# Reading four block offsets with one register load, on SyncE and on TensorE, in a mixture-of-experts kernel

## The chip, the cores and the metric

The kernel runs on one core of one Trainium2 chip. The metric is the device time of one execution in microseconds (us); the time of a kernel is the median of several runs.

## The reference

The input is a batch of 8 sequences of 256 tokens of 128 features. Three layers follow each other:

```python
x = x + 0.5 * ffn_layer(layernorm(x), ...)
x = x + attention_layer(layernorm(x), ...)
x = x + 0.5 * ffn_layer(layernorm(x), ...)
```

`ffn_layer` has an attention of its own and then a mixture of 32 experts, of which each token takes the best 4. With `h2` the normalised tokens (2048 of them) this second half is:

```python
glogits = h2 @ gate_w + gate_b
topv, topi = jax.lax.top_k(glogits, 4)
gw = jax.nn.softmax(topv, axis=-1)
combine = zeros((N, 32)).at[arange(N)[:, None], topi].add(gw)
def body(acc, we):
    wu, wd, ce = we                       # 128 x 256, 128 x 128, one weight for each token
    ug = h2 @ wu
    u, g = ug[:, :128], ug[:, 128:]
    return acc + ce[:, None] * (silu(g) * u @ wd), None
```

The change lies in this part, which the kernel runs twice, once for each `ffn_layer`.

## The kernel before

Each token's row is written four times into the DRAM tensor `routed`, once for each chosen expert, in a region of that expert. GpSimd does this with indirect transfers (L1645) during the attention. When all rows are there, the expert stage, `experts(number)` on each engine, begins. Its first steps compute a plan: the rows of an expert are cut into blocks of 128, at most 96 blocks in all (`NBLOCKS`), and VectorE writes for each block the number of its first row in `routed` (`block_rows`, L1339) and the offset of its expert's weights in SBUF (`block_w`, L1333). Both are rows of 96 whole numbers in SBUF, known only at run time, so an engine that needs one must load it into a register.

The blocks are worked in 24 groups (`NGROUPS`) of 4 (`GROUP`). The weights of all experts lie in SBUF (`weights`, 384 numbers per expert and partition: 256 for the first product, 128 for the second). For each group g:

- SyncE loads four row offsets into registers (`sp.value_load`, L705), waits from g = 7 on until the row slot is free again (L709; `XSLOTS` = 7), and issues four transfers of 128 rows from `routed` to `rows_in` (L711). In the profile `rows_in` is named qT, since it lies in that tensor's space; eT, eh and their kin are named prob, `ey` is yraw, `weights` is shared.
- TensorE transposes the four blocks (`turn_rows`, L958), ScalarE copies them to SBUF (`copy_x`, L1515), TensorE multiplies by the first weights (`ups`, L968), ScalarE applies silu (`silu`, L1524), VectorE multiplies (`gated`, L1348), TensorE transposes (`turn_h`, L979), VectorE copies (`copy_h`, L1355), TensorE multiplies by the second weights (`downs`, L987), VectorE weighs the rows (`weigh_rows`, L1364).
- GpSimd scatters the four results to their answers in DRAM with four indirect transfers (L1698). There are four slots for results (`YSLOTS`).

The order of TensorE's work is written out by hand in a loop over g: `turn_rows(g + 2)`, `ups(g + 1)`, `turn_h(g)`, `downs(g - 1)`. Ahead of the loop stand the offsets of groups 0 and 1, `turn_rows(0)`, `turn_rows(1)` and `ups(0)`. So the first `downs`, that of group 0, comes behind `turn_rows(3)` and `ups(2)`. The four weight offsets of group g + 2 are loaded one by one with `pe.value_load` (`offset`, L951): two inside `ups(g + 1)`, behind its first and its third product by number (b = 1 and b = 3), one between `ups` and `turn_h`, one between `turn_h` and `downs`.

The profile marks them with a q behind the engine's name (SPq, PEldq) and doesn't count them as busy time of the engine. An address worked out from a register, as for `weights[:, bass.ds(at[b], ...)]`, makes a further FUSED_REGOPS ahead of the matmul or transfer.

Of the kernel before, what the change touches and what calls it, by code (L numbers as in the profile page):

```python
# [25 lines left out]
P = 128  # L26
# [9 lines left out]
E, TOPK, DFF = 32, 4, 128  # L36
# [8 lines left out]
GROUP = 4  # L45
# [4 lines left out]
XROWS = E * PITCH + P  # L50
# [3 lines left out]
EW = 2 * DFF + D  # L54
# [310 lines left out]
def build(nc, x, table, masks, ffn_w, mid_w, columns, rows, w_up, w_down, out):  # L365
# [4 lines left out]
    with ExitStack() as ctx:  # L370
        def sb(name, shape, dt=F32):
            return ctx.enter_context(nc.sbuf_tensor(name, shape, dt))
# [100 lines left out]
        block_rows = sb("block_rows", [P, NBLOCKS], I32)  # L473
        block_w = sb("block_w", [P, NBLOCKS], I32)
# [134 lines left out]
        def _(sp):  # L609
# [86 lines left out]
            def experts(number):  # L696
                S = moe[number]
                L = layers[2 * number]
                sp.wait_ge(pads_zero, 16)
                sp.wait_ge(*S.at("plan_step", 4))  # L700
                for n in range(4):
                    sp.wait_ge(*L.signals.at(f"sent{n}", BATCH * 32))

                for g in range(NGROUPS):
                    rows = [sp.value_load(block_rows[0:1, GROUP * g + b:GROUP * g + b + 1], min_val=0,  # L705
                                          max_val=XROWS - P) for b in range(GROUP)]
                    if g >= XSLOTS:
                        old = g - XSLOTS
                        sp.wait_ge(*S.at(f"y_sent{old % YSLOTS}", 16 * GROUP * (old // YSLOTS + 1)))  # L709
                    for b, at in enumerate(rows):  # L710
                        sp.dma_start(rows_in[:, g % XSLOTS, b, :], routed[bass.ds(at, P), :])\  # L711
                            .then_inc(S[f"x_loaded{g % XSLOTS}"], 16)
                for n in range(YSLOTS):
                    sp.wait_ge(*S.at(f"y_sent{n}", 16 * GROUP * (NGROUPS // YSLOTS)))

            sp.wait_ge(cleared, 1)
            program(sp, attention, experts)
            for b in range(BATCH):
                sp.dma_start(last_answers[:, 2 * b:2 * b + 2, :], answers.rearrange("(t p k) d -> p t (k d)", p=P, k=TOPK)[:, 2 * b:2 * b + 2, :])\
# [9 lines left out]
        def _(pe):  # L729
# [199 lines left out]
            def experts(number):  # L929
                S = moe[number]  # L930
                ones = tb[0:E, T_ONE:T_ONE + P]

                L = layers[2 * number]
                pe.wait_ge(*L.signals.at("pick_ready", TILES))
                pe.wait_ge(*L.signals.at("picked", TILES - 1))
                pe.wait_ge(*L.signals.at("place_step", 3 * TILES))
                pe.matmul(ps[0:E, BANK_XT, 0:TILES], picked[:, :], mk[:, B_ONE:B_ONE + TILES], start=True, stop=False)
                pe.matmul(ps[0:E, BANK_XT, 0:TILES], earlier[:, :], mk[:, B_ONE:B_ONE + TILES],
                          start=False, stop=True).then_inc(S["count_full"], 1)
                pe.wait_ge(*S.at("nb_step", 3))  # L940
                pe.matmul(ps[0:E, BANK_HT, 0:NBLOCKS], mk[0:E, B_UPTO:B_UPTO + E], nb[:, 0:NBLOCKS],
                          start=True, stop=True).then_inc(S["end_full"], 1)
                pe.wait_ge(*S.at("end_step", 4))
                pe.matmul(ps[:, BANK_Y, 0:2 * NBLOCKS], ones, chosen[:, :, :].rearrange("e a b -> e (a b)"),
                          start=True, stop=True).then_inc(S["plan_full"], 1)
                pe.wait_ge(*S.at("plan_step", 4))
                pe.wait_ge(*S.at("w_loaded", 16 * E))

                def offset(g, b):
                    c = GROUP * g + b  # L950
                    return pe.value_load(block_w[0:1, c:c + 1], min_val=0, max_val=(E - 1) * EW)  # L951

                def turn_rows(g):
                    pe.wait_ge(*S.at(f"x_loaded{g % XSLOTS}", 16 * GROUP * (g // XSLOTS + 1)))
                    if g >= 1:
                        pe.wait_ge(*S.at("xT_ready", g))
                    for b in range(GROUP):
                        last = pe.transpose(ps[:, BANK_XT, b * P:(b + 1) * P], rows_in[:, g % XSLOTS, b, 0:D], ident)  # L958
                    last.then_inc(S["x_full"], 1)

                def ups(g, at, ahead):

                    pe.wait_ge(*S.at("xT_ready", g + 1))
                    if g >= 2:
                        pe.wait_ge(*S.at("h_ready", g - 1))
                    for b in range(GROUP):
                        to = ps[:, BANK_UP + 2 * (g % 2) + b // 2, 256 * (b % 2):256 * (b % 2) + 256]
                        last = pe.matmul(to, eT[:, g % 2, b, :], weights[:, bass.ds(at[b], 2 * DFF)],  # L968
                                         start=True, stop=True)
                        if ahead is not None and b in (1, 3):  # L970
                            ahead.append(offset(g + 1, b // 2))
                    last.then_inc(S["up_full"], 1)

                def turn_h(g):
                    pe.wait_ge(*S.at("h_ready", g + 1))
                    if g >= 1:
                        pe.wait_ge(*S.at("hT_ready", g))
                    for b in range(GROUP):
                        last = pe.transpose(ps[:, BANK_HT, b * P:(b + 1) * P], eh[:, g % 2, b, :], ident)  # L979
                    last.then_inc(S["h_full"], 1)  # L980

                def downs(g, at):
                    pe.wait_ge(*S.at("hT_ready", g + 1))
                    if g >= 2:
                        pe.wait_ge(*S.at("y_ready", g - 1))
                    for b in range(GROUP):
                        last = pe.matmul(ps[:, BANK_Y + g % 2, b * P:(b + 1) * P], ehT[:, g % 2, b, :],  # L987
                                         weights[:, bass.ds(at[b] + 2 * DFF, D)], start=True, stop=True)
                    last.then_inc(S["y_full"], 1)

                at = {g: [offset(g, b) for b in range(GROUP)] for g in range(2)}
                turn_rows(0)
                turn_rows(1)
                ups(0, at[0], None)
                for g in range(NGROUPS + 1):
                    more = g + 2 < NGROUPS
                    if more:
                        turn_rows(g + 2)
                        at[g + 2] = []
                    if g + 1 < NGROUPS:  # L1000
                        ups(g + 1, at[g + 1], at[g + 2] if more else None)
                    if more:
                        at[g + 2].append(offset(g + 2, 2))
                    if g < NGROUPS:
                        turn_h(g)
                    if more:
                        at[g + 2].append(offset(g + 2, 3))
                    if g >= 1:
                        downs(g - 1, at[g - 1])

            program(pe, attention, experts)

# [738 lines left out]
```

## Time and profile before

| | us |
|---|---|
| median of 3 runs | 1281.7 |
| lowest and highest | 1280.55, 1283.63 |
| the profiled execution, its own time | 1278.44 |
| its span in the trace | 1276.3 |
| TensorE matmul busy | 1016.5 (80%) |
| VectorE busy | 824.4 (65%) |
| GpSimd busy | 602.8 (47%) |
| ScalarE busy | 560.2 (44%) |

The span runs from the first to the last instruction of the program in the trace; all positions in the text (391.95 and the like) are us from its start. The busy shares are averages over the whole run. The two expert stages are stretches in which other limits hold than in the attention layers: their transfers of rows start at 369.0 and at 1110.0, and their last scatters at 513.9 and 1254.3.

### The profile page before, as it was taken

How to read it: one execution, taken by the hardware profiler on the slowest of the kernel's cores; microseconds unless marked ns; L12 is line 12 of the kernel's file. 1: busy time of each engine (PE TensorE's matmuls, PEld its weight loads, DVE VectorE, ACT ScalarE, POOL GpSimd, SP SyncE). 2: the span in 40 equal slices, each digit the busy share in tenths (PEclk: the TensorE clock that was granted, in tenths of full speed). 3: DMA queues.
4: the chain of work that ended last, by engine and by line, in shares of the span. 5: the costliest groups of instructions: out<-in, count | busy, mean ns of one | idle time of the engine just before them, and what ended most of it. 6: DMA issues, size and time to landing. Idle time of an engine off the chain costs nothing.

```text
span 1276.3 us, 25295 instructions
## 1 busy us (share of the span) xinstructions
PE 1016.5 (80%) x7773; PEld 730.2 (57%) x7834; DVE 824.4 (65%) x2020; ACT 560.2 (44%) x2140; POOL 602.8 (47%) x762
## 2 busy tenths in 40 slices
PE   2799999998738884399999988999999988288760
PEld 1576666676526663255555555776676665166550
DVE  4788888986414333377777778888898865234334
ACT  0456655556412220155555554565555565032210
POOL 1424555654335777422233332245565544537772
PEclk9899999999959998699999999999999999699985
DMA  8122222110013331100000001122231100133324
GB/s 258 50 90 73 86 85 91 58 56 20 18 49 91 99 100 30 59 26 17 17 17 2 2 34 51 59 89 76 91 107 55 49 25 19 42 86 94 95 58 165
DMA packets 86239, 82.53 MB, mean 65 GB/s; under 512 B 15951, under 2 KB 66792, under 8 KB 86112
## 3 DMA queue, kind: packets, MB, share of 16 engines
q1 hardware_dynamic: 69376, 60.61, 15.8%
q0 software_dynamic: 10240, 17.35, 4.1%
q10 hardware_dynamic: 6496, 2.95, 0.9%
q8 instruction: 69, 1.13, 0.4%
q14 instruction: 58, 0.48, 0.1%
HBM read 39.22 MB, written 24.91 MB: 50 GB/s over the span
## 4 chain that ended last, share of the span: by engine, by line
PE 58%; DVE 12%; issue 10%; POOL 8%; SPq 4%; DMA 4%; ACT 4%; POOLq 0%; DVEq 0%
PE ps L873 10%; PE ps L828 7%; PE ps L890 7%; PE ps L758 6%; PE ps L855 6%; POOL answers L1698 5%; PE ps L792 4%; PE ps L780 3%; PE ps L820 3%; ACT prob L1428 2%; SPq L711 2%; PE ps L968 2%; DVE shift L1146 2%; SPq L705 2%; PE ps L901 2%
## 5 line engine op out<-in xcount | busy, mean ns | idle before, releaser
L1428 ACT ACTIVATE prob<-ps,shift 128x128 f32<-128x128 f32 (+1 forms) x768 | 312.4, 421 | 123.4 <-DVE shift L1146 122.6
L1698 POOL DMA_INDIRECT answers<-yraw,qT x192 | 187.9, 978 | 111.3 <-DVE yraw L1364 58.8
L1146 DVE TENSOR_REDUCE shift<-ps 128x4 f32<-128x512 f32 (+1 forms) x192 | 182.6, 951 | 51.2 <-PE ps L828 24.3
L873 PE MATMUL ps<-tb,prob 128*128 128x128 f32 x1152 | 171.0, 284 | 0.1
L1151 DVE COPY pT<-ps 128x512 f32<-128x512 f32 x192 | 131.7, 686 | 44.4 <-PE ps L873 44.2
L873 PEld LDWEIGHTS ps<-tb,prob 128*128 128x128 f32 x1152 | 123.2, 142 | 63.9 <-issue 60.6
L1428 ACT ACTIVATION_READ_ACCUMULATOR prob<-ps,shift 128x1 f32 x768 | 158.5, 206 | 0.0
L1645 POOL DMA_INDIRECT routed<-row_out,row_at x128 | 129.2, 1009 | 25.8 <-issue 22.8
L890 PE MATMUL ps<-pT,v 128*64 128x256 f32 x768 | 111.6, 396 | 11.6 <-issue 8.9
L828 PE MATMUL ps<-keyT,qT 64*128 64x256 f32 (+1 forms) x1024 | 119.4, 352 | 0.0
L1457 ACT ACTIVATE yraw<-ps 128x256 f32<-128x256 f32 x128 | 49.2, 384 | 154.7 <-PE ps L890 154.7
L855 PE MATMUL ps<-shared,mid_q 128*128 128x256 f32 (+1 forms) x256 | 107.4, 515 | 2.0 <-POOL shared L1583 1.2
L828 PEld LDWEIGHTS ps<-keyT,qT 64*128 64x128 f32 x1024 | 78.4, 188 | 40.5 <-issue 32.1
L1515 ACT ACTIVATE prob<-ps,col 128x512 f32<-128x512 f32 x48 | 33.0, 687 | 153.2 <-PE ps L958 153.2
L1355 DVE COPY prob<-ps 128x512 f32<-128x512 f32 x48 | 33.2, 691 | 102.5 <-PE ps L979 102.5
L968 PE MATMUL ps<-shared,prob 128*128 x384 | 95.6, 394 | 0.0
L1567 POOL TENSOR_TENSOR qT<-rot_a,swapped 128x512 f32<-128x512 f32 x64 | 81.3, 1274 | 26.7 <-issue 13.9
L758 PE MATMUL ps<-xT,wf 128*128 128x256 f32 x320 | 86.1, 396 | 4.0 <-ACT xT L1418 2.9
L1093 DVE SCALAR_TENSOR_TENSOR rot_b<-ps,bias_col,tb 128x256 f32<-128x256 f32 x160 | 69.7, 477 | 26.1 <-PE ps L758 20.7
L1597 POOL TENSOR_TENSOR rstd<-powers,minus_half 128x4 f32<-128x4 f32 (+1 forms) x24 | 22.2, 927 | 119.4 <-DVE powers L1058 72.0
L968 PEld LDWEIGHTS ps<-shared,prob 128*128 128x128 f32 x384 | 72.3, 199 | 8.9
L890 PEld LDWEIGHTS ps<-pT,v 128*64 128x64 f32 x768 | 46.2, 136 | 49.6 <-issue 29.5
(155 smaller groups left out, 1758.5 us busy)
## 6 DMA issues: line engine op xcount, KB each, us to landing
swapped<-rot_b SPq DMA_DIRECT2D x160, 128.0 KB, 2.1
qT<-routed SPq DMA_DIRECT2D x192, 68.0 KB, 1.9
shared<-in_w_up SPq DMA_DIRECT2D x32, 256.0 KB, 3.2
shared<-in_w_down SPq DMA_DIRECT2D x32, 128.0 KB, 2.8
swapped<-answers SPq DMA_DIRECT2D x8, 512.0 KB, 3.7
shared<-answers SPq DMA_DIRECT2D x8, 512.0 KB, 6.8
answers<-yraw,qT POOLq DMA_INDIRECT x192
routed<-nothing ACTq DMA_DIRECT2D x1, 2244.0 KB, 10.4
```

Of the source, the lines that this page charges most:

```text
L758: last = pe.matmul(misc[:, n * T:(n + 1) * T], w[:, 0:P], xT[:, :], start=True, stop=True)
L828: last = pe.matmul(ps[:, bank + side, T * n:T * n + keys(lt)], qT[rows, j, 2 * g + n, q0:q0 + P], keyT[rows, j, g // 2, 0:keys(lt)], start ...
L855: last = pe.matmul(to, q, heads, start=behind, stop=not behind and n == 1)
L873: last = pe.transpose(ps[:, BANK_SIDE + bank, h * P:(h + 1) * P], prob[:, s % 4, h, c * P:(c + 1) * P], ident)
L890: last = pe.matmul(y[DH * side:DH * side + DH, 0:2 * P], v[:, j, c, at:at + DH], pT[:, s % 2, c, 2 * P * side:2 * P * side + 2 * P], start ...
L968: last = pe.matmul(to, eT[:, g % 2, b, :], weights[:, bass.ds(at[b], 2 * DFF)], start=True, stop=True)
L1146: dve.tensor_reduce(shift[:, lt % 2, 4 * g:4 * g + 4], score_view(L, s, lt), AX.X, ALU.max, negate=True)\
L1151: dve.tensor_copy(pT[:, s % 2, 0, :], ps[:, BANK_SIDE + L.turned[k, s][0][0], :]).then_inc(S["pT_ready"], 1)
L1428: last = act.activation(prob[:, s % 4, h, 0:keys(lt)], score_view(L, s, lt)[:, h, :], ACT.Exp, bias=shift[:, lt % 2, one:one + 1], accum_o ...
L1567: pool.tensor_tensor(to.rearrange("p n t -> p (n t)"), rot_a[:, r % RING, :], swapped[:, r % RING, :], ALU.add)\
L1645: pool.indirect_dma_start(routed, bass.IndirectOffsetOnAxis(row_at[:, lt, n:n + 1], 0), row_out[:, lt, n, :], None).then_inc(S[f"sent{lt}" ...
L1698: pool.indirect_dma_start(answers, bass.IndirectOffsetOnAxis(rows_in[:, g % XSLOTS, b, R_ID:R_ID + 1].bitcast(U32), 0), ey[:, g % YSLOTS, ...
```

## The change

On SyncE, four `value_load` of one element each become one call that loads four neighbouring elements of `block_rows` into four registers. On TensorE the same is done with `block_w`, and the place changes: the four offsets of group g + 2 are no longer loaded at four places but together, behind `ups(g + 1)` and ahead of `turn_h(g)`. The bounds stay as they are.

```diff
+                def row_offsets(g):
+                    _, values = nc.values_load_multi_w_load_instructions(
+                        block_rows[0:1, GROUP * g:GROUP * (g + 1)], engines=(mybir.EngineType.SP,), min_val=0,
+                        max_val=XROWS - P)
+                    return values
+
                 for g in range(NGROUPS):
-                    rows = [sp.value_load(block_rows[0:1, GROUP * g + b:GROUP * g + b + 1], min_val=0,
-                                          max_val=XROWS - P) for b in range(GROUP)]
+                    rows = row_offsets(g)
...
-                def offset(g, b):
-                    c = GROUP * g + b
-                    return pe.value_load(block_w[0:1, c:c + 1], min_val=0, max_val=(E - 1) * EW)
+                def offsets(g):
+                    _, values = nc.values_load_multi_w_load_instructions(
+                        block_w[0:1, GROUP * g:GROUP * (g + 1)], engines=(mybir.EngineType.PE,), min_val=0, max_val=(E - 1) * EW)
+                    return values
...
-                def ups(g, at, ahead):
+                def ups(g, at):
...
-                        if ahead is not None and b in (1, 3):
-                            ahead.append(offset(g + 1, b // 2))
...
-                at = {g: [offset(g, b) for b in range(GROUP)] for g in range(2)}
+                at = {g: offsets(g) for g in range(2)}
                 turn_rows(0)
                 turn_rows(1)
-                ups(0, at[0], None)
+                ups(0, at[0])
                 for g in range(NGROUPS + 1):
                     more = g + 2 < NGROUPS
                     if more:
                         turn_rows(g + 2)
-                        at[g + 2] = []
                     if g + 1 < NGROUPS:
-                        ups(g + 1, at[g + 1], at[g + 2] if more else None)
+                        ups(g + 1, at[g + 1])
                     if more:
-                        at[g + 2].append(offset(g + 2, 2))
+                        at[g + 2] = offsets(g + 2)
                     if g < NGROUPS:
                         turn_h(g)
-                    if more:
-                        at[g + 2].append(offset(g + 2, 3))
                     if g >= 1:
                         downs(g - 1, at[g - 1])
```

## Rows read from the trace of the kernel before

**Rows 1.** Waits, GpSimd, whole span: who waited for whom, us in total, times, longest

```profile
POOL answers L1698 <- DVE yraw L1364: 58.8, 20, 27.0
POOL answers L1698 <- issue: 52.4, 172, 0.3
```

**Rows 2.** Timeline of GpSimd (last scatter of stage one), and the chain behind it

```profile
513.88 0.98 POOL L1698 DMA_INDIRECT answers<-yraw,qT  x1 [0.30 <-issue]
...
513.88 2.08 DMA answers<-yraw,qT
```

**Rows 3.** L705, L951 (two stretches) and L711: duration ns min/median/max, first and last start

```profile
L705 SPq TENSOR_LOAD <-block_rows x192: 260/267/489, 366.3 to 1220.4; - x192
L705 SPq FUSED_REGOPS  x192: 147/152/184, 366.9 to 1220.7; - x192
...
L951 PEldq TENSOR_LOAD <-block_w x7: 295/301/312, 362.5 to 366.4; - x7
...
L951 PEldq TENSOR_LOAD <-block_w x4: 296/298/309, 386.2 to 388.5; - x4
...
L711 SPq MOVE qT<-routed x192: 29/29/39, 369.0 to 1222.6; - x192
```

**Rows 4.** Chain of waits on SyncE's queue, group 1 of stage one: start, us, what

```profile
371.03 0.27 SPq L705
371.33 0.15 SPq L705
...
373.39 0.33 SPq L711
...
375.32 0.27 SPq L705
```

**Rows 5.** Timeline, start of stage one: start, us, engine, line, operation [idle before <-releaser]

```profile
376.86 1.11 PE L958 MATMUL ps<-tb,qT 128*128 128x128 f32 x4 [3.08 <-DMA qT<-routed]
...
377.77 3.62 PE L968 MATMUL ps<-shared,prob 128*128 x8
...
381.49 1.01 PE L958 MATMUL ps<-tb,qT 128*128 128x128 f32 x4
...
384.07 0.60 PE L979 MATMUL ps<-tb,prob 128*128 128x128 f32 x4
...
385.84 0.66 PE L958 MATMUL ps<-tb,qT 128*128 128x128 f32 x4 [1.17 <-DMA qT<-routed]
...
389.27 1.15 PE L987 MATMUL ps<-shared,prob 128*128 x8 [0.17 <-issue]
...
391.95 0.99 POOL L1698 DMA_INDIRECT answers<-yraw,qT  x1 [27.03 <-DVE yraw L1364]
```

**Rows 6.** Chain of waits, TensorE, a group late in stage two

```profile
1217.06 0.44 PE ps L958 x4
...
1219.66 1.07 PE ps L987 x8
1220.73 0.44 PE ps L958 x4
```

**Rows 7.** Timeline, TensorE, start of stage two

```profile
1122.00 1.10 PE L958 MATMUL ps<-tb,qT 128*128 128x128 f32 x4
...
1124.67 0.60 PE L979 MATMUL ps<-tb,prob 128*128 128x128 f32 x4
...
1126.35 0.66 PE L958 MATMUL ps<-tb,qT 128*128 128x128 f32 x4 [1.09 <-DMA qT<-routed]
...
1129.75 1.15 PE L987 MATMUL ps<-shared,prob 128*128 x8
```

**Rows 8.** Timeline, VectorE, the last weighing of stage one

```profile
496.88 0.69 DVE L1364 SCALAR_TENSOR_TENSOR yraw<-ps,qT 128x512 f32<-128x512 f32 x1 [0.44 <-PE ps L987]
```

**Rows 9.** Windows: stretch, length, busy us (instructions) of five engines, PEclk, DMA share, GB/s

```profile
372.00:382.00 10.00, 6.15 (x19) 4.49 (x20) 0.00 (x0) 3.23 (x4) 0.00 (x0) 0.50 0.24 58
...
442.00:452.00 10.00, 6.99 (x40) 5.29 (x39) 3.27 (x5) 2.26 (x4) 7.83 (x8) 1.00 0.34 91
```

## The prediction

> **What bounds the kernel now.** I read the waits first, because the change touches only SyncE's and TensorE's streams in the two expert stages. GpSimd's scatter of the answers (L1698) has two kinds of idle time in the whole run [rows 1]: 52.4 us in 172 pieces of 0.3 us between one scatter and the next, and 58.8 us behind the weighing on VectorE, of which one piece is 27.0 us. So GpSimd waits once, for the first result, and then runs without a break. The timeline shows it: the first scatter of stage one starts at 391.95 [rows 5], the last at 513.88 [rows 2], and 95 steps between them make 1.283 us each, a scatter of 0.98 and a gap of 0.30. The chain goes on from there: the last scatter lands 2.08 us after its start [rows 2], and the next layer's fetch waits for that. A group of four blocks therefore costs GpSimd 5.13 us, and the expert stage ends 122 us after its first scatter, whatever the other engines do, as long as they stay ahead. They do: the last weighing of stage one starts at 496.88 [rows 8], 17 us before the last scatter. What can be won is the start, and it counts once in each of the two stages.
>
> The start is a chain on SyncE and TensorE. One offset costs SyncE a load of 0.267, a bounds check (fused register operations, 0.152) and a short assertion [rows 3]. With the gaps, four offsets fill 371.03 to 373.24 (the first transfer at 373.39 less the 0.15 that every transfer needs ahead of it), 2.21 us or 0.55 each; the four transfers then take until 375.32, 2.08 us [rows 4]. TensorE's timeline shows what these 4.29 us a group do [rows 5]: the transposes of group 1 wait 3.08 us for their rows, those of group 3 wait 1.17 us. The first `downs` (L987, 389.27) stands behind the transposes of group 3 (385.84) in TensorE's order, and the first scatter behind that.
>
> **SyncE's part.** A single load starts at 371.03 and its check at 371.33 [rows 4], so a load with its gap is 0.30 us. Three of four go: 0.90 us less a group. The checks stay, four in a row, since each value keeps its bounds. The price of a load into four registers is in no row. Below: no dearer than a load into one, 0.27; nothing excludes that. Above: every register is paid as a load of its own, 4 x 0.27 = 1.07. I take 0.03 for each further register, by the MOVE of 0.029 that writes one register on the same queue [rows 3], because a load's 0.27 is nearly ten times that, which I take for the way to memory and back, made once: this is the choice on which the sum rests. Saved are 0.90 - 0.09 = 0.81 us a group. Rows of group n then come (n + 1) x 0.81 earlier: 1.62 for group 1, 2.43 for group 2, 3.24 for group 3.
>
> The Trainium skill ("Runtime: NRT & Kernel Launch", Instruction fetch mechanics) speaks against this: it puts a register load at about 200 ns per register even in bulk. That would make a four-register load 0.80 us, and by that estimate the sum below would be 3.4 us and the time 1278.3. Single loads of 0.26 to 0.31 here are near its figure; no row has a bulk one.
>
> **TensorE's start.** The transposes of group 1 move from 376.86 to 375.24, and `ups(0)` behind them ends 1.6 us earlier, near 379.8; group 2's rows are there by then, so its transposes move only from 381.49 to about 379.8, by 1.7, as the matmuls from 372 to 382 run at a granted clock of 0.50, 1.2 GHz [rows 9], and nothing says that this ends sooner. `turn_h(0)` (384.07 before [rows 5], and four transposes in a row take 0.44 [rows 6]) ends near 382.8; group 3's rows are there at 382.6. So group 3's transposes start near 382.8 instead of 385.84: 3.0 us gained, TensorE's share of the limit now as large as SyncE's.
>
> **TensorE's offsets.** Before, four single loads per group: two sit inside `ups` and two in the holes behind `ups` and `turn_h` (four loads from 386.2 to 388.5 [rows 3]). Now one load with four checks stands between `ups` and `turn_h`. A step of single loads is 0.65 us (362.5 to 366.4 in six steps [rows 3]), of which the load is 0.30, load and gap by my share of the gaps 0.36, and check and assertion 0.29; the new piece is 0.36 + 0.09 + 4 x 0.29 = 1.6 us. The queue reaches it some 0.6 us after the transposes' start (the old first load at 386.2 had two address operations still behind it), leaves it at 2.2, and `ups` keeps the array busy to 2.2 after the start as well (0.44 to 0.49 of transposes, 1.73 of `ups`). It is hidden behind `ups`; if that cover were gone it would cost its 1.6 us once per group, against the 5.13 of GpSimd. The holes go: in the old trace 385.84 to 389.27 is 3.43 us from transposes to `downs` [rows 5], while in the one stretch where the queue was ahead of the array the same distance is 1217.06 to 1219.66, 2.60 us [rows 6]; after a wait it is some 0.05 more. Gained at the first `downs`: 3.43 - 2.65 = 0.78. Between groups the period can fall from 4.5 to 3.7 us [rows 6], which buys nothing further: GpSimd needs 5.13. The first two groups' offsets are read while TensorE waits for rows, worth nothing. `gated(1)`, `copy_h(0)` and ScalarE's `silu` move with `ups` and were ready before their users.
>
> **Sum.** Stage one: 3.0 + 0.8 = 3.8 us. Stage two: group 3's transposes stood at 1126.35 after a wait of 1.09 and `downs` at 1129.75 [rows 7]; group 2's had no wait (1122.00) and gain 1.6, so `turn_h(0)` (1124.67 and 0.44) ends near 1123.5, where group 3's rows are there already (1123.1): group 3 starts 2.85 earlier; with 3.40 - 2.65 = 0.75 it makes 3.6. The steps after the first scatter are GpSimd's and don't change. Later loads of SyncE are hidden by its wait for free row slots from the eighth group on. Total 7.4 us, from 1278.44 (the profiled execution: span 1276.3 and 2.1 around it) to 1271.0. The median of the runs shown, 1281.7, lies 3.3 higher; what I forecast is a median, 1281.7 - 7.4 = **1274.3**. About 0.2%, 2.6 us, is what a measurement of this kernel can tell from no change.
>
> **Rivals.**
> A, the load is paid per register. One load is 1.07 on SyncE; a group's offsets take 1.07 + 0.03 + 4 x 0.255 = 2.12 instead of 2.21, so group 3 comes 0.36 earlier. On TensorE the piece is 1.20 + 0.06 + 1.16 = 2.42 and ends 3.0 after the transposes, `turn_h` is 0.5 later and `downs`, with no second hole, 0.2 later. Together 0.15 earlier a stage: 1281.4, no change. The same holds if the call should turn out to issue four loads. For it: nothing in the rows shows a bulk load. Against: the ratio of 0.27 to 0.03. 13%, shared with prices between. The Trainium skill's rule above, at this trace's price of a load, is this rival.
>
> B, slower: the four-register load is dearer than four loads. It decides from 1.16 us for the load on SyncE (1.16 + 0.03 + 1.02 = 2.21) and 1.0 on TensorE. At four times the longest load in the trace (0.49), 1.96: each group 0.80 later, 3.2 at group 3; TensorE's piece 3.2, `turn_h` 1.3 and `downs` 0.9 later; 4.1 a stage, 8.2 together: 1289.9. Against: the 0.49 is one load of 192, whose median is 0.267 [rows 3]. 4%.
>
> C, the clock. With its holes closed TensorE has a longer pause per group of GpSimd's. If the granted clock fell to 0.50 there (`ups(0)` took 3.62 us at that clock [rows 5], against 1.73 in [rows 6] where it was higher), a group of 3.7 would take about 7.4, 2.3 over the pace, and the lead of some 12 us (the last weighing of [rows 8] against the last group's first scatter, three steps before 513.88) would be gone in six groups; ten more would cost 23 us a stage, 1320 in all. Against: from 442 to 452 TensorE was busy for 6.99 of 10 us and the clock stayed 1.00 [rows 9], and the work per 5.13 us is the same as before. 2%.
>
> D, more is gained: a load of four at 0.27 exactly. SyncE saves 0.09 more a group, 0.2 at group 1, on which TensorE's start hangs: 0.4 us in all, 1273.9. Part of the main case.
>
> **The numbers.** Main case 81%, A 13%, B 4%, C 2%. The main case with the bounds of the load (from 1273.9 to about 1278) and the 1.5 us by which the runs stray gives 1272.0 to 1279.5; the rest of A, B and C lie outside. Faster by over 0.2%: the main case and the cheaper part of A, 0.83. Within 0.2%: 0.12. Slower: 0.05.
>
> **What would show it.** L705's successor has 48 loads, near 0.36 us on SyncE, and 192 checks. The offsets of a group take 1.4 us instead of 2.21. The first scatter comes 3.8 and 3.6 us earlier against the wait on the send, the idle time of 27.0 is shorter by as much, and 122 us lie between first and last scatter as before. The waits of L979 and L987 on "issue" go to nearly nothing. If loads take 0.8 or more, the step on the load's price was wrong; if the first scatter comes early and the stage doesn't end early, GpSimd starves, and the bound was wrong.

## The result, and the profile after

| | before | after |
|---|---|---|
| median of 4 runs, us | 1282.24 | 1272.54 |
| lowest and highest | 1280.55, 1283.63 | 1269.94, 1273.92 |
| the profiled execution, span | 1276.3 | 1271.8 |

The ratio after to before is 0.9923 with a 95% interval from 0.9902 to 0.9943: the kernel is faster by 0.8%, by more than the 0.2% that can be told from nothing. (The table has four runs of each; the first three of before gave the 1281.7 of the prediction. Of the executions of before that ran beside e5 to e8 one took 5419.99 us, and the ratios leave it out as slow.)

Where it came from can be read at the start of each expert stage. The waits of the kernel after, for GpSimd's scatter and for VectorE's weighing (who waited for whom, us in total, times, longest):

```profile
POOL answers L1699 <- issue: 55.5, 182, 0.3
...
POOL answers L1699 <- DVE yraw L1365: 48.6, 10, 23.5
...
DVE yraw L1365 <- PE ps L991: 9.4, 45, 0.5
```

The short gaps between scatters are what they were, 0.3 us each. The longest wait of the whole run can't be set against that of [rows 1], since 27.0 belongs to stage one and 23.5 to stage two. Stage by stage the wait for the first result went from 27.03 to 22.63 in stage one, and in stage two from the first to the second of these rows (before, then after), 2.77 us less:

```profile
1132.42 0.99 POOL L1698 DMA_INDIRECT answers<-yraw,qT  x1 [26.31 <-DVE yraw L1364]
...
1127.86 0.99 POOL L1699 DMA_INDIRECT answers<-yraw,qT  x1 [23.54 <-DVE yraw L1365]
```

VectorE's wait for `downs` (L991) was 32.2 us before and is 9.4. The holes ahead of `downs` are gone: the idle time of TensorE and its weight loads that ended on "issue" there went from 32.3 us (L987) to 0.3 (L991). Ahead of `turn_h` it went from 32.5 (L979) to 8.3 (L983).

SyncE's and TensorE's loads (L705, L955; duration in ns, least, median and most, first and last start):

```profile
L705 SPq FUSED_REGOPS  x192: 147/152/180, 369.0 to 1214.4; - x192
...
L705 SPq TENSOR_LOAD <-block_rows x48: 296/298/512, 368.5 to 1213.3; - x48
...
L955 PEldq TENSOR_LOAD <-block_w x48: 328/332/517, 363.7 to 1220.3; - x48
```

There are 48 loads instead of 192 on each queue and as many checks as before. A load of four registers takes 0.298 us on SyncE against 0.267 for one [rows 3], 0.332 against 0.300 on TensorE: 0.010 for each further register. In the chain of waits one group reads (start, us, what):

```profile
372.25 0.31 SPq L705
372.59 0.15 SPq L705
...
373.62 0.04 SPq L716
...
375.69 0.30 SPq L705
```

Offsets take 372.25 to 373.62, 1.37 us (2.21 before), the whole group to 375.69, 3.44 us (4.29 in [rows 4]). What TensorE makes of it, in the timeline of stage one (its columns as in [rows 5]):

```profile
377.29 1.12 PE L964 MATMUL ps<-tb,qT 128*128 128x128 f32 x4 [2.28 <-DMA qT<-routed]
...
378.20 3.03 PE L974 MATMUL ps<-shared,prob 128*128 x8
...
381.11 0.66 PE L964 MATMUL ps<-tb,qT 128*128 128x128 f32 x4
...
383.34 0.60 PE L983 MATMUL ps<-tb,prob 128*128 128x128 f32 x4
...
384.38 0.66 PE L964 MATMUL ps<-tb,qT 128*128 128x128 f32 x4 [0.44 <-DMA qT<-routed]
...
387.08 1.06 PE L991 MATMUL ps<-shared,prob 128*128 x8
...
389.67 0.99 POOL L1699 DMA_INDIRECT answers<-yraw,qT  x1 [22.63 <-DVE yraw L1365]
```

Positions can't be compared directly, since the attention before the stage took 2.1 us longer in this execution; 1.4 of it is one piece, a run of matmuls that takes 308.21 to 310.02 before and 308.84 to 312.09 after, where the granted clock was 0.62 (308.0 to 312.5; before it was 1.00). I count from the start of GpSimd's last send into `routed` (L1645 before, L1646 after): 363.96 before, 366.08 after. From there the first scatter came at 27.99 us before and comes at 23.59 after, 4.40 sooner. Group 1's transposes come at 11.21 instead of 12.90, 1.69 sooner; group 3's at 18.30 instead of 21.88, 3.58 sooner; and from these to `downs` 2.70 us pass instead of 3.43, 0.73 less. The remaining 0.09 lies between `downs` and the first scatter.

Stage two, the same timeline:

```profile
1118.21 0.60 PE L964 MATMUL ps<-tb,qT 128*128 128x128 f32 x4
...
1122.52 0.66 PE L964 MATMUL ps<-tb,qT 128*128 128x128 f32 x4 [1.54 <-DMA qT<-routed]
...
1125.29 1.06 PE L991 MATMUL ps<-shared,prob 128*128 x8
```

Group 3 waits 1.54 us for its rows here. The reason stands on SyncE's queue, in the transfers of that group (L716, 1117.9 to 1120.7):

```profile
L716 SPq DMA_DIRECT2D qT<-routed x4: 332/334/1464, 1118.0 to 1120.7; - x4
```

One of the four issues took 1.46 us instead of 0.33. The stage's first scatter comes 24.49 us after the last send (27.27 before), 2.78 sooner. Together the two starts give 7.18 us.

The rest of each stage is as it was. The last scatter of stage one:

```profile
511.56 0.98 POOL L1699 DMA_INDIRECT answers<-yraw,qT  x1 [0.31 <-issue]
```

It starts 121.89 us after the first (121.93 before), in stage two 121.91 (121.91 before). VectorE's last weighing now even waits for a free result slot:

```profile
493.38 0.69 DVE L1365 SCALAR_TENSOR_TENSOR yraw<-ps,qT 128x512 f32<-128x512 f32 x1 [1.09 <-DMA answers<-yraw,qT]
```

It starts 18.2 us before the last scatter, 17.0 in [rows 8] and [rows 2].

### The profile page after: what moved, and what is told of

Same layout as the page of the kernel before. It is cut to its first block, busy times and chain, and to the rows that moved or that the text cites. A ratio compares the mean times of both kernels' runs of the same rounds, so it can differ in the third digit from the quotient of the medians.

```text
span 1271.8 us, 25068 instructions
## 1 busy us (share of the span) xinstructions
PE 1017.6 (80%) x7834; PEld 739.3 (58%) x7834; DVE 823.7 (65%) x2020; ACT 559.1 (44%) x2140; POOL 602.6 (47%) x762
## 4 chain that ended last, share of the span: by engine, by line
PE 58%; DVE 12%; POOL 10%; issue 10%; DMA 4%; ACT 3%; SPq 2%; POOLq 0%; DVEq 0%
PE ps L878 11%; PE ps L833 7%; POOL answers L1699 7%; PE ps L895 7%; PE ps L763 7%; PE ps L860 6%; PE ps L797 4%; PE ps L785 3%; PE ps L825 3%; ACT prob L1429 2%; PE ps L906 2%; DVE shift L1147 2%; PE ps L974 2%; DVE xn L1074 2%; POOL routed L1646 2%
## 5 line engine op out<-in xcount | busy, mean ns | idle before, releaser
L1646 POOL DMA_INDIRECT routed<-row_out,row_at x128 | 129.2, 1009 | 25.9 <-issue 23.2
L895 PE MATMUL ps<-pT,v 128*64 128x256 f32 x768 | 112.1, 398 | 11.4 <-issue 8.8
L974 PE MATMUL ps<-shared,prob 128*128 x384 | 102.2, 414 | 0.0
L964 PE MATMUL ps<-tb,qT 128*128 128x128 f32 x192 | 33.8, 303 | 63.9 <-DMA qT<-routed 63.9
L974 PEld LDWEIGHTS ps<-shared,prob 128*128 128x128 f32 x384 | 76.9, 211 | 10.3
```

The lines of the kernel that those rows point to most:

```text
L895: last = pe.matmul(y[DH * side:DH * side + DH, 0:2 * P], v[:, j, c, at:at + DH], pT[:, s % 2, c, 2 * P * side:2 * P * side + 2 * P], start ...
L1646: pool.indirect_dma_start(routed, bass.IndirectOffsetOnAxis(row_at[:, lt, n:n + 1], 0), row_out[:, lt, n, :], None).then_inc(S[f"sent{lt}" ...
```

## The experiments

The theory: time is won only ahead of the first scatter of each stage, most of it by SyncE's shorter offsets, the rest by the holes that went from TensorE's order. The rivals: TensorE's part is the larger; the new place of the loads is what gains, not the joint load; the later groups count too; and something outside the two starts became faster. The table gives for each kernel the time from the start of the last send to the start of the first scatter in its profile ("start"; the span from first to last scatter is 121.9 to 122.0 in all of them), its median and its ratio to the kernel before on the same chip.

| kernel | start one | start two | both, against before | median, us | ratio (95%) |
|---|---|---|---|---|---|
| before | 27.99 | 27.27 | 0 | 1281.6 to 1283.6 | 1 |
| after | 23.59 | 24.49 | -7.2 | 1272.54 | 0.9923 (0.9902 to 0.9943) |
| e1, after again | 23.67 | 24.58 | -7.0 | 1270.51 | 0.9925 (0.9897 to 0.9953) |
| e2, SyncE alone | 24.44 | 24.12 | -6.7 | 1276.84 | 0.9958 (0.9940 to 0.9975) |
| e3, TensorE alone | 27.23 | 26.40 | -1.6 | 1278.89 | 0.9968 (0.9952 to 0.9985) |
| e4, new place, single loads | 25.13 | 24.47 | -5.7 | 1274.09 | 0.9941 (0.9921 to 0.9961) |
| e5, joint for groups 0 to 3 | 23.62 | 24.63 | -7.0 | 1272.14 | 0.9920 (0.9893 to 0.9948) |
| e6, eight by one load | 23.80 | 24.73 | -6.7 | 1270.99, one run | |
| e7, three groups early | 19.69 | 20.78 | -14.8 | 1264.88 | 0.9871 (0.9845 to 0.9898) |
| e8, no bounds checks | 21.52 | 21.83 | -11.9 | 1267.07 | 0.9890 (0.9866 to 0.9913) |
| e9, nine unused matmuls | 23.80 | 23.33 | -8.1 | 1270.06 | 0.9901 (0.9874 to 0.9929) |
| e10, early and nine | 19.31 | 19.28 | -16.7 | 1264.51 | 0.9867 (0.9843 to 0.9891) |
| e11, early, nine, no checks | 20.02 | 18.62 | -16.6 | 1263.45 | 0.9837 (0.9810 to 0.9865) |
| e12, early, seven, no checks | 18.26 | 18.40 | -18.6 | 1263.09 | 0.9852 (0.9827 to 0.9877) |

**e1, the changed kernel again.** No edit.

> The changed kernel once more, beside the others on the same chip. In the first profiles the stretch from the last send into routed to the first scatter of answers went from 28.0 to 23.6 us in stage one and from 27.3 to 24.5 in stage two, 7.2 together, while the medians differ by 9.7. Theory (only the two starts count): 7 to 9 us faster than before, 121.9 us between first and last scatter in both stages, and the rest of the difference of medians is drift in parts that the change does not touch. Rival (something outside the two starts is faster too): a third stretch, the middle layers or the tail, is shorter by 2 us or more in this profile as well.

The starts repeat within 0.1 us, 23.67 and 24.58; the median is 11.4 us under that of before, by the ratio 9.6. No third stretch is shorter in the profile: the time to the last send of stage one is 3.4 us longer than in before's, the middle layers (last scatter of stage one to last send of stage two) 591.66 against 591.27, the tail 21.75 against 22.00. So the rival finds nothing in this profile. What it points at, that the runs gain more than the starts, is taken up below.

**e2, SyncE's part alone.** The changed kernel's `row_offsets` in the kernel before; TensorE loads one by one:

```diff
+                    rows = row_offsets(g)
...
                         if ahead is not None and b in (1, 3):
                             ahead.append(offset(g + 1, b // 2))
```

> SyncE loads four offsets at once, TensorE loads one by one at the four old places. Theory (the row transfers set the start of group 3, TensorE's holes add 0.8 a stage): the stretch from the last send to the first scatter is 3 to 3.6 us shorter than before, so the whole is 6 to 7 us faster. Rival (TensorE's own loads hold the start): under 2 us faster in all.

The starts are 3.55 and 3.15 shorter, as expected; the whole is faster by the ratio's 0.0042, 5.4 us (3.2 to 7.7), where 6 to 7 were expected.

**e3, TensorE's part alone.** `offsets` and its new place as in the changed kernel; SyncE loads one by one:

```diff
-                    rows = row_offsets(g)
+                    rows = [sp.value_load(block_rows[0:1, GROUP * g + b:GROUP * g + b + 1], min_val=0,
+                                          max_val=XROWS - P) for b in range(GROUP)]
```

> TensorE loads four offsets at once behind ups, SyncE loads one by one. Theory: rows come as before, only the two holes ahead of the first downs go, 0.8 us a stage, 1.6 in all. Rival (TensorE's loads are the larger part): 4 us or more. Rival (nothing of it counts while rows are late): 0.

The starts are 0.76 and 0.87 shorter, 1.63 together: the price of the two holes, to a tenth. The whole is faster by 4.1 us (1.9 to 6.2), which is more than the starts show, and as much as the rival asked for. In the starts SyncE's part is by far the larger one (6.7 against 1.6); the whole times, 5.4 and 4.1, don't tell the two apart. The starts of e2 and e3 add up to 8.3 us, 1.1 more than the 7.2 of the changed kernel, whose stage two has the long issue of 1.46 us that neither of them has at that place.

**e4, the new place with single loads.**

```diff
                 def offsets(g):
-                    _, values = nc.values_load_multi_w_load_instructions(
...
+                    return [pe.value_load(block_w[0:1, GROUP * g + b:GROUP * g + b + 1], min_val=0,
+                                          max_val=(E - 1) * EW) for b in range(GROUP)]
```

> As the changed kernel, but TensorE's four offsets, now together behind ups, are four single loads with their checks: 4 x 0.65 = 2.6 us in one piece instead of the 1.5 of the four-register load. Theory (the piece is hidden up to about 1.6 us): turn_h starts some 3.2 us after the transposes instead of 2.2, downs 1.0 us later than in the changed kernel, so each stage's start is 1 us later (2 us in all), and the period of 4.7 us stays under the 5.13 of GpSimd. Rival (the move of the place is what gains): as fast as the changed kernel.

The timeline of stage one of this kernel:

```profile
385.63 0.60 PE L963 MATMUL ps<-tb,qT 128*128 128x128 f32 x4
...
388.50 0.63 PE L982 MATMUL ps<-tb,prob 128*128 128x128 f32 x4 [0.55 <-issue]
388.97 1.06 PE L990 MATMUL ps<-shared,prob 128*128 x8
```

A hole of 0.55 stands ahead of `turn_h`, none ahead of `downs`; from the transposes to `downs` 3.34 us pass against 2.70 in the changed kernel, so the piece of four single loads comes out from under `ups` by 0.64 in stage one. In stage two it is the 1.0 that was expected: from the transposes at 1124.55 to `downs` at 1128.32 are 3.77 us against 2.77, with this hole ahead of `turn_h`:

```profile
1127.86 0.63 PE L982 MATMUL ps<-tb,prob 128*128 128x128 f32 x4 [0.92 <-issue]
```

The start of stage one is 1.5 later than the changed kernel's, but 0.9 of that is there already at group 3's transposes (19.21 after the last send against 18.30), and is not the loads': in this execution `ups(0)` ran at the half clock to its end, 3.62 us. The start of stage two is the same as in the changed kernel, where SyncE's long issue holds it. Against e2, which differs only in TensorE's place, the starts are 0.7 and 0.35 longer, so in the starts the place alone doesn't gain; the joint load is what makes the piece fit. The whole times (ratios 0.9941 and 0.9958, with intervals that overlap) don't show this loss.

**e5, the joint load only where it should count.**

```diff
-                    rows = row_offsets(g)
+                    rows = row_offsets(g) if g < 4 else \
+                        [sp.value_load(block_rows[0:1, GROUP * g + b:GROUP * g + b + 1], min_val=0,
+                                       max_val=XROWS - P) for b in range(GROUP)]
```

> SyncE loads four offsets at once only for groups 0 to 3 and one by one for groups 4 to 23; TensorE as in the changed kernel. Theory (only what stands ahead of the first scatter counts): as fast as the changed kernel, the stretch from the last send to the first scatter 23.6 and 24.5 us (23 if SyncE's queue is not disturbed), 121.9 between first and last scatter. Rival (the later loads count too, for GpSimd runs short of results): 1 us or more longer between first and last scatter.

Starts 23.62 and 24.63, 121.96 and 121.95 from first to last scatter, median 1272.14: no difference from the changed kernel. Twenty of the 24 joint loads per stage on SyncE are worth nothing that shows.

**e6, eight registers by one load.**

```diff
-                        block_rows[0:1, GROUP * g:GROUP * (g + 1)], engines
+                        block_rows[0:1, GROUP * g:GROUP * (g + 2)], engines
...
+                    if g % 2 == 0:
+                        both = row_offsets(g)
+                    rows = both[GROUP * (g % 2):GROUP * (g % 2) + GROUP]
```

> SyncE reads eight offsets with one load for two groups. A four-register load took 0.298 us, a single one 0.267: 0.010 for each further register. Theory (one way to memory, then a small price per register): the load of eight takes 0.34 us. Rival (a load fetches four words at once): 0.56 or more. Eight checks stand ahead of group 0's transfers, so its transposes come 1.1 us later, group 1's 0.3 earlier; the start of the stage moves by under 0.5 us.

L705 in this kernel:

```profile
L705 SPq TENSOR_LOAD <-block_rows x24: 521/524/734, 369.4 to 1205.2; - x24
```

0.524 us, where the small price per register gave 0.34. The theory is out, and the rival (0.56 or more) comes near: 1, 4 and 8 registers cost 0.267, 0.298 and 0.524, which fetches of four words each would explain. No load of 2, 3, 5, 6 or 7 registers was run, so that the step lies at four is not shown. Four is cheap for what it brings; eight costs nearly as much as two loads of four (0.596).

**e7, offsets of three groups read before the rows are there.** SyncE needs only the plan for them and waits some 5 us more for the last send:

```diff
                 sp.wait_ge(*S.at("plan_step", 4))
+                early = [row_offsets(g) for g in range(3)]
                 for n in range(4):
                     sp.wait_ge(*L.signals.at(f"sent{n}", BATCH * 32))
...
-                    rows = row_offsets(g)
+                    rows = early[g] if g < 3 else row_offsets(g)
```

> As the changed kernel, but SyncE reads the offsets of groups 0 to 2 while it waits for the last rows to be sent. Theory (rows come 1.4, 2.7 and 4.1 us earlier for groups 0, 1 and 2; group 1's transposes come 2.7 earlier and ups(0) with them; from there TensorE is the limit): the stretch from the last send to the first scatter is 2.2 to 2.7 us shorter than in the changed kernel in each stage, 5 us in all, 12 against before. Rival (TensorE's own cold start is the limit already): under 1 us in all against the changed kernel.

TensorE's timeline in stage one:

```profile
370.79 1.11 PE L966 MATMUL ps<-tb,qT 128*128 128x128 f32 x4 [9.38 <-DMA qT<-routed]
372.88 1.12 PE L966 MATMUL ps<-tb,qT 128*128 128x128 f32 x4 [0.98 <-DMA qT<-routed]
373.79 2.94 PE L976 MATMUL ps<-shared,prob 128*128 x8
376.57 0.60 PE L966 MATMUL ps<-tb,qT 128*128 128x128 f32 x4
```

Groups 0 and 1 come 2.1 us apart, the bare time of four transfers, and in stage one nothing waits for rows afterwards. The starts are 3.9 and 3.7 shorter than the changed kernel's, more than the 2.2 to 2.7 expected: I had taken that TensorE would be held by its slow start, but group 2 follows group 1 after 3.69 here and after 3.82 in the changed kernel, so the gain at group 1 (3.0) carries through and the wait of group 3 goes on top. In stage two one issue of group 3 took 1.79 us and its transposes still wait for rows:

```profile
1110.77 0.66 PE L966 MATMUL ps<-tb,qT 128*128 128x128 f32 x4 [0.95 <-DMA qT<-routed]
```

The median is 7.7 us under the changed kernel's.

**e8, no bounds checks** on either engine (the arguments that ask for them at run time are replaced by a reason to leave them out; the values are held by the plan, where it takes a minimum, and nothing that is computed changes).

```diff
-                        max_val=XROWS - P)
+                        max_val=XROWS - P,
+                        skip_runtime_bounds_check_because="...")
```

> As the changed kernel without the bounds checks of the loaded values, on both engines; nothing computed changes. Theory (four checks of 0.26 us, 1.06 a group, are now the larger part of SyncE's 1.37): the offsets of a group take some 0.35 us, rows of group 1 come 2.1 us earlier, and the start 2 us a stage, 4 in all against the changed kernel. TensorE's piece, from 1.5 to 0.4 us, is hidden either way. Rival (the checks stand where the queue waits anyway): no change against the changed kernel.

The starts are 2.1 and 2.7 shorter than the changed kernel's, 4.7 together where 4 were expected; the median is 5.5 lower. The load with its gap fills 371.49 to 371.83, 0.34 us where the offsets of a group took 1.37 with their checks: with the joint load the four checks are the larger part. Part of the gain of stage two is not theirs, since no issue of this kernel's start took over 0.4 us.

**e9, nine unused matmuls** on TensorE while it waits for rows.

```diff
+                for n in range(9):
+                    pe.matmul(ps[:, BANK_UP + n % 4, :], ident, weights[:, 0:512], start=True, stop=True)
                 at = {g: offsets(g) for g in range(2)}
```

> As the changed kernel, with nine matmuls of 128x512 whose results nobody reads on TensorE behind the wait for the weights, while it waits for rows (the granted clock was 0.50 there). Theory (where SyncE's rows set the pace, a faster array gains little): the clock is 1.00 or near it when ups(0) runs, ups(0) takes 1.9 us instead of 3.0, but group 2's and group 3's rows come as before, so the start is 0.3 to 0.8 us shorter a stage. Rival (TensorE's half clock sets the start): 1.5 us or more a stage.

```profile
362.55 9.57 PE L996 MATMUL ps<-shared,tb 128*128 128x512 f32 x18 [0.92 <-DVE block_rows L1342]
372.60 0.66 PE L964 MATMUL ps<-tb,qT 128*128 128x128 f32 x4 [0.48 <-DMA qT<-routed]
376.00 1.11 PE L964 MATMUL ps<-tb,qT 128*128 128x128 f32 x4 [2.74 <-DMA qT<-routed]
376.91 3.14 PE L974 MATMUL ps<-shared,prob 128*128 x8
```

Group 0's four transposes take 0.66 instead of 1.12: the clock had risen. After an idle 2.74 us group 1's take 1.11 again and `ups(0)` 3.14 instead of the 1.9 expected: it had fallen back. In stage two it is the same (1.07 after 2.62 us of idle time, `ups(0)` 3.20). The starts, 23.80 and 23.33, are 0.2 longer and 1.2 shorter than the changed kernel's. The 1.2 is not the clock's: this kernel has no long issue at group 3, whose transposes come 18.05 after the last send instead of 19.15. So the experiment didn't do what it was meant to, since `ups(0)` was not faster; e10 does.

**e10, three groups early and nine unused matmuls.** The edits of e7 and e9 together.

> As the kernel that reads three groups' offsets during the wait, with the nine unused matmuls. There rows come early and TensorE's cold ups(0) is the limit. Theory: ups(0) takes 1.9 us instead of 2.9 and the transposes of group 2 and all behind them come 1 to 1.5 us earlier a stage, 2 to 3 in all against that kernel. Rival (rows or the first silu are the limit): under 0.5 a stage. If the nine matmuls last too long, group 0's transposes come later than 6.1 us after the last send and the gain shrinks by that.

Here `ups(0)` takes 1.89 us (2.94 in e7) and the starts are 19.31 and 19.28, 0.4 and 1.5 shorter than e7's, 1.9 in all where 2 to 3 were expected. Of the 1.5 some 0.9 goes with the wait for rows that e7's long issue caused in stage two. What is left is about the rival's: group 3 waits for its rows again, 0.29 and 0.60 us. The nine matmuls last until 371.77, 7.3 after the last send, so group 0 comes 1.2 later than in e7, which had been allowed for. The median doesn't tell the two apart (1264.51 and 1264.88).

**e11, both and no checks.** The edits of e10 and e8.

> Offsets of three groups read early, no bounds checks, nine unused matmuls. Theory (the checks of groups 0 to 2 are hidden already; group 3's are hidden behind TensorE's work): no more than 0.5 us a stage faster than the same with checks. Rival (gains of the parts add): 2 us a stage faster, as the checks alone gave.

Starts 20.02 and 18.62. In stage one the nine matmuls took 11.07 us (9.81 in e10) and cost more than the checks; in stage two the start is 0.66 shorter than e10's, a little over the 0.5 expected. The checks are far from the 2 us a stage that they were worth alone: the parts don't add.

**e12, seven unused matmuls.** As e11 with `range(7)`.

> As e11 with seven unused matmuls instead of nine, which lasted 9.7 to 11.1 us there and held group 0's transposes back to 7.2 and 8.6 us after the last send into routed (6.1 without them). Theory: seven end before the rows come, group 0 starts 6.1 after the last send, the clock stays up, and the first scatter comes 17.6 us after the last send (18.6 and 20.0 in e11, 19.3 with checks and nine). Rival (the array has gone idle for long enough that the clock falls back, as in e9): ups(0) takes 2.9 us or more and the stretch is 18.5 or longer.

TensorE's timeline in stage two:

```profile
1095.06 7.66 PE L1000 MATMUL ps<-shared,tb 128*128 128x512 f32 x14 [0.93 <-DVE block_rows L1346]
1103.80 0.66 PE L968 MATMUL ps<-tb,qT 128*128 128x128 f32 x4 [1.09 <-DMA qT<-routed]
```

Here the matmuls end before the rows come and the clock outlasts 1.09 us of idle time. Starts 18.26 and 18.40 against 17.6 expected; in stage one the seven took 9.31 us and still held group 0 back to 6.8 after the last send. Median 1263.09, ratio 0.9852: 9 us under the changed kernel and 18 under the kernel before; e7, e10, e11 and e12 can't be told apart by their ratios. Most of this is e7's, which keeps the checks and has no unused work.

## Why the prediction was right, and where its terms were off

The forecast was 1274.3 us, 7.4 less than before; measured were 1272.54 and 9.7 less, on the side forecast and 0.5 us inside the fast edge of the range (1272.0). That it lies inside is in part luck: the same kernel's median in e1 is 1270.51, outside it. Within the expert stages the mechanism, a gain ahead of the first scatter and nowhere else, is borne out by the unchanged 121.9 us, by e5, and by e2 and e3, whose starts (6.7 and 1.6) stand to each other as the prediction had them.

**The load's price.** The choice on which the sum rested was 0.03 for each further register; it is 0.010. SyncE's offsets take 1.37 us instead of the forecast 1.40. Rival A, in which each register is paid in full, is out for four registers: three more cost 31 ns together. Rival B (1.16 us and more) is out too. The Trainium skill ("Runtime: NRT & Kernel Launch", Instruction fetch mechanics) puts a TENSOR_LOAD at about 200 ns per register even in bulk, in a sentence on the register loads that the runtime adds. For this load from SBUF the measurement, 298 ns for four, decides against carrying that figure over, as the prediction's estimate of 0.80 us did.

**TensorE's start, stage one.** This term was too small: 3.0 was forecast for the start of group 3, 3.58 was measured. The step that failed is that the matmuls up to group 2 keep their half clock as long as before. `ups(0)` took 3.03 us instead of 3.62, because the clock rose in its midst, and group 2's transposes came 2.50 sooner instead of 1.7. When the clock rises varies: `ups(0)` took 3.62 in all four starts with single loads on SyncE (before, e3), and in the 16 with joint loads and no unused matmuls 2.85 to 3.45 but for three, two of e8 and one of e4, with 3.62. Group 3 then waited 0.44 for rows: SyncE, not TensorE, was the limit there.

**Stage two.** Here 3.6 was forecast and 2.78 measured, since SyncE spent 1.46 us on one issue, a term that the sum doesn't have. In stage two one of the transfers 2 to 4 of group 3 was as long in e1 (1.52), e5 (1.39), e6 (1.22) and e7 (1.79), and none was in e2, e4 and e8 to e12, though SyncE's code is the same in e1, e2, e4 and e9. So it comes again with the same program but is not set by SyncE's code alone; its cause is open. The two misses nearly cancel, by luck: 4.4 and 2.8 against 3.8 and 3.6, 7.2 against 7.4.

**TensorE's offsets.** 0.78 and 0.75 were forecast for the holes ahead of `downs`; the distance from the transposes to `downs` shrank by 0.73 and, from 3.40 to 2.77, by 0.63, and e3 shows 0.76 and 0.87 for the starts. The cover of `ups` was claimed to hide 1.6 us of loads and checks; e4 shows the edge of it, for the 2.6 of single loads stick out by 0.64 and 1.0. It doesn't hide all of the joint piece either: the waits on "issue" ahead of `turn_h` were to go to nearly nothing, and 8.3 of 32.5 us are left, in 31 pieces, which costs nothing while GpSimd sets the pace.

**The clock rival, C.** What it feared came in part. In the window that answers to [rows 9] the clock stays up after the change, but in the next one it doesn't; the rows are after, after, and before:

```profile
442.00:452.00 10.00, 6.30 (x41) 5.08 (x39) 3.96 (x6) 1.88 (x3) 7.57 (x8) 1.00 0.34 92
452.00:462.00 10.00, 8.89 (x39) 7.81 (x40) 1.98 (x3) 2.08 (x4) 7.56 (x9) 0.66 0.41 110
...
452.00:462.00 10.00, 8.59 (x52) 6.83 (x52) 4.04 (x7) 2.88 (x5) 7.57 (x8) 1.00 0.37 100
```

From 392 to 492 the granted clock of before is 1.00 in every ten microseconds, and that of after lies under 0.9 in four of them (0.87, 0.84, 0.66, 0.83). It came back each time, and it cost nothing: TensorE had the lead, and 121.89 us lie between first and last scatter. That the closed holes cause the dips is not shown: before has them in stage two (0.94 and 0.89 between 1203 and 1223), and in stage one e3 has three while e4 has none.

**The part that the sum doesn't have.** The profiled executions differ by 4.5 us, the medians by 9.7, the starts by 7.2. The profiled execution of after was the slowest of its four. The stretches that the change doesn't touch vary by more than this: the time to the last send of stage one was 363.96 to 367.31 us over the profiles here, the middle layers took 586.4 to 594.5. So 7.2 is shown and the further 2.5 is not explained by a row. In the changed kernel's own profile the other stretches lost time (the send 2.1 later, the middle layers 0.5 longer), which is the 4.5. The 2.5 may not be chance alone: in every kernel but e2 the ratio gives more than the starts, by 0.3 to 4.6 us (e3: 4.1 against 1.6), and e2 is the one kernel whose TensorE code is that of before. That something in TensorE's stream also shortens the middle layers fits this; no profile shows it, and it stays open.

## What to carry to other kernels

A register load here costs nearly the same for four neighbouring words as for one (31 ns more), and eight cost nearly twice as much as four. My reading is that the price is that of a way to memory for each four words; only these three sizes were measured. Look next at what the sequencer does with each value; here the bounds checks (0.26 us each) became the larger part, and reading values while the queue waits for something else (e7) was worth as much as the whole change. And where one engine runs without a break behind a start-up, as GpSimd does here, count the gain once per start-up, and only in what stands ahead of it.

## What the runs showed of the hardware that was not expected

The middle layers' time moves by some microseconds between profiles in which the expert stages are all that differs. One place shows a part of it. The window of the kernel before (columns as in [rows 9]) is:

```profile
573.00:577.00 4.00, 4.00 (x11) 1.80 (x11) 1.97 (x5) 1.78 (x9) 0.00 (x0) 0.57 0.02 8
```

and a window of the kernel after that starts at the same point of the program to within half a microsecond:

```profile
571.00:575.00 4.00, 4.00 (x24) 1.90 (x24) 3.28 (x8) 2.34 (x12) 0.00 (x0) 1.00 0.00 0
```

TensorE is busy all through both. At a granted clock of 0.57 it gets through 11 matmuls, at 1.00 through 24. The same matmuls take from 573.30 to 577.24 before, 3.94 us, and from 570.82 to 573.07 after, 2.25 us, so this one dip cost 1.7 us. The dips come at different places in different profiles: in stage one of the kernel after (see rival C), at 308.8 in its attention, and not in the kernel before there. How much of the difference between two profiles they make in all was not worked out, and what sets them off is open.
